# Edge sums of a graph network with the one-hot as the stationary operand, and what moves to VectorE and GpSimd with it

## The chip, the cores and the metric

The kernel runs on one core of a Trainium2 chip (trn2). The metric is the device time of one execution in microseconds. The engines are TensorE (PE in the rows; PEld its weight loads), VectorE (DVE), ScalarE (ACT), GpSimd (POOL) and SP, which here only issues DMAs (SPq in the rows).

## The reference

Two graph layers over 6250 nodes with 128 features and 200,000 edges, sorted by destination, with 16 attributes each. Cut to what matters:

```python
h = relu(layernorm(x))
x = x + L0(h)                     # two gcn convolutions over the edges, each: product, segment sum, layernorm
h = relu(layernorm(x))
# L1:
e = relu(bn(edge_attr @ ee_w1 + ee_b1)) @ ee_w2 + ee_b2      # one message per edge
agg_edge = segment_sum(e, dst, 6250)                         # sum of messages by destination
h = h + agg_edge
z = h + segment_sum(h[src], dst, 6250)
z = relu(bn(z @ mlp_w1 + mlp_b1)); z = relu(bn(z @ mlp_w2 + mlp_b2))
x = x + z
```

## The kernel before, in words

**Neighbour sums as a dense product.** An early stage counts, for each pair of nodes, the edges between them, and writes the counts to DRAM as bytes. Each of the three sums over neighbours (two of L0, one of L1) is then a product of this count matrix with the node table. `dense_pass(layer, groups)` does it: 17 groups of columns, each in 8 pieces of 6 or 7 source slices, so 136 chunks. Per chunk ScalarE converts bytes to fp32r (`ring`, three buffers, L1184 in layer 0 and L1187 in the others) and TensorE runs 12 or 14 matmuls of 368 columns (`add_chunk`, L1264), with the node table split into a high part and a rest (`parts`). After 8 chunks VectorE adds the group's bank to `acc` (`add_group`, L1194).

**A pass's opening.** In the first 8 chunks each piece of the node table comes from DRAM into `table` (two buffers, `load_table`, L1120); ScalarE writes the high part (L1169), VectorE subtracts for the rest (L1228).

**Edge messages beside it.** The messages before their second product do not depend on the node layers, so they are computed in the first two passes, one edge group per chunk. A group is 4 steps; a step is one tile of 256 edges against one window of `EWIN` = 64 destination nodes. 782 tiles and 98 windows give 879 steps and 220 groups. Per group e:
- SP loads the attributes of 4 tiles, chosen by cells read from `tile_row` (`load_features`, L1139, two buffers).
- TensorE multiplies by the edge weights into banks 2 to 5 (`feature_products`, L1274).
- ScalarE takes the relu of all 1024 columns into `edge_msg` (L1176).
- VectorE makes a one-hot of the destination against the window, 8 x 64 columns (`make_onehot`, L1200).
- TensorE sums the messages: `edge_msg` is the weight, the one-hot of 64 columns moves, in fp32 (`sum_messages`, L1286, 8 matmuls that the profile shows as 16 records). The result is features by nodes, in bank 6 or 7.
- VectorE adds the 4 results of 64 columns to `acc_edge` at a column read from `wcol_row` (`add_sums`, L1214).

**Order.** It is written out by hand, by chunk number n. TensorE: chunk n, sums of group n - 1, products of group n. ScalarE: relu of group n - 3, conversion of chunk n. VectorE: one-hot of group n - 2, adds of group n - 4. SP: features of groups 0 and 1 among the first two table pieces, then the other six pieces, then one group of features after the other, each when the products of the group two before are done. Each `nc.Block()` ends in a barrier of all engines.

**Around the passes.** `gcn_nodes` multiplies by the layer's weights, adds a bias row and normalizes; `add_edges` multiplies `acc_edge` by the second edge weight and adds it to the nodes; `start_layer` turns the nodes by 50 transposes in 13 quads, ScalarE copying each out (L777).

## Time and profile before

| | |
|---|---|
| median of 3 runs | 3020.91 us (3020.25 to 3021.78) |
| the profiled execution's own time | 3023.17 us |
| its span, first to last instruction | 3021.4 us |
| mean granted TensorE clock | 0.895 of full speed |
| TensorE busy | 2090.9 us |
| VectorE busy | 1507.1 us |
| ScalarE busy | 1501.1 us |
| GpSimd busy | 172.1 us |

The times of the rows are from the profiled execution, counted from the span's start. Dense pass 0 runs from about 1135 to 1753 us, pass 1 from about 1842 to 2418 us, pass 2 from about 2580 to 2880 us. Busy times are sums over the whole span; a matmul's record is longer than its share of the engine, as matmuls are pipelined.

### The profile page before, as it was taken

What the parts mean: (1) busy time and instruction counts of PE and PEld (TensorE: products, weight loads), DVE (VectorE), ACT (ScalarE), POOL (GpSimd) and SP (SyncE); (2) the same over time, 40 slices, a digit from 0 to 9 for tenths busy, and PEclk for the clock granted to TensorE, in tenths of its full rate; (3) what the DMA queues carried; (4) which work ended last, traced back from release to release, by engine and by line L of the source; (5) the groups of instructions that cost most, each with busy time, mean ns of one, the idle gap of its engine ahead of it and who ended that gap; (6) DMA issues with size and microseconds to landing.
All of it is one profiled execution on the core that took longest, in us unless ns stands there. A gap on an engine that the chain in (4) does not pass through costs nothing. (4 is left out here: it accounts for less than half of the span.)

```text
span 3021.4 us, 49343 instructions
## 1 busy us (share of the span) xinstructions
PE 2090.9 (69%) x15249; PEld 1822.6 (60%) x15251; DVE 1507.1 (50%) x4011; ACT 1501.1 (50%) x1737; POOL 172.1 (6%) x98
## 2 busy tenths in 40 slices
PE   3841245555555556999999943999999922499961
PEld 1420133333333336999999943999999912499941
DVE  5974589999999982333333251333333056100001
ACT  0000101234566665666666723666666900599970
POOL 1584100000000000000000000000000010000000
PEclk9975589999999997999999976999999966799985
DMA  3321100011112224222222204222222220443303
GB/s 111 128 82 54 53 7 22 35 46 49 65 71 79 80 84 146 78 78 78 78 78 79 73 3 149 78 78 78 78 78 78 95 69 23 172 157 134 148 1 85
DMA packets 134266, 238.54 MB, mean 79 GB/s; under 512 B 24287, under 2 KB 109894, under 8 KB 127555
## 3 DMA queue, kind: packets, MB, share of 16 engines
q1 hardware_dynamic: 126580, 226.69, 21.5%
q0 software_dynamic: 7504, 9.47, 1.1%
q8 instruction: 108, 1.77, 0.2%
q14 instruction: 74, 0.61, 0.1%
HBM read 179.94 MB, written 56.06 MB: 78 GB/s over the span
## 5 line engine op out<-in xcount | busy, mean ns | idle before, releaser
L1264 PE MATMUL bank<-ring,parts 128*128 128x368 f32 x4998 | 909.3, 337 | 95.1 <-ACT ring L1187 75.3
L1264 PEld LDWEIGHTS bank<-ring,parts 128*128 128x128 f32 x4998 | 838.3, 190 | 124.6 <-issue 98.3
L1012 PE MATMUL bank<-hot_key,hot_low 128*128 128x400 bf16 x1968 | 405.0, 352 | 335.2 <-DVE hot_key L1031 285.4
L1031 DVE TENSOR_SCALAR hot_key<-key_iota,key_steps,worth_steps 128x400 bf16<-128x400 bf16 x1968 | 599.5, 379 | 0.0
L1187 ACT ACTIVATE ring<-raw 128x2208 fp32r<-128x2208 uint8 (+1 forms) x272 | 556.5, 2080 | 12.6 <-DMA raw<-counts 9.5
L1012 PEld LDWEIGHTS bank<-hot_key,hot_low 128*128 128x128 bf16 x1968 | 275.4, 145 | 465.3 <-issue 437.1
L1286 PEld LDWEIGHTS bank<-onehot,edge_msg 128*128 128x128 f32 x3520 | 427.0, 193 | 8.2 <-ACT edge_msg L1176 8.2
L1200 DVE TENSOR_TENSOR onehot<-node_iota,dst_steps 128x512 f32<-128x512 f32 x220 | 152.3, 692 | 555.0 <-PE bank L1286 554.9
L1286 PE MATMUL bank<-onehot,edge_msg 128*128 128x64 f32 x3520 | 421.2, 273 | 7.6 <-ACT edge_msg L1176 7.6
L1176 ACT ACTIVATE edge_msg<-bank 128x1024 f32<-128x1024 f32 x220 | 225.8, 1026 | 369.2 <-PE bank L1274 369.2
L960 ACT ACTIVATE staged<-bank 128x400 uint16<-128x400 f32 x391 | 196.2, 502 | 427.1 <-PE bank L1012 417.5
L1184 ACT ACTIVATE ring<-raw 128x2208 fp32r<-128x2208 uint8 (+1 forms) x136 | 282.3, 2076 | 6.6 <-DMA raw<-counts 5.7
L1214 DVE TENSOR_TENSOR acc<-acc,bank 128x64 f32 x880 | 192.9, 219 | 111.6 <-PE bank L1286 12.7
L962 ACT ACTIVATE bank<-empty 128x400 f32<-128x400 bf16 x391 | 197.7, 506 | 0.0
L1194 DVE TENSOR_TENSOR acc<-acc,bank 128x368 f32<-128x368 f32 x51 | 27.3, 535 | 340.1 <-PE bank L1264 339.9
L1027 DVE TENSOR_TENSOR hot_low<-low_iota,low_steps 128x1024 bf16<-128x1024 bf16 x246 | 168.8, 686 | 13.5 <-PE bank L1012 9.2
L1274 PE MATMUL bank<-edge_w,attr_ring 17*128 17x128 f32 x3520 | 161.9, 298 | 16.6 <-DMA attr_ring<-in_attr_tiles 16.6
L1274 PEld LDWEIGHTS bank<-edge_w,attr_ring 17*128 17x128 f32 x3520 | 119.6, 187 | 32.5 <-DMA attr_ring<-in_attr_tiles 17.9
L1400 POOL TENSOR_TENSOR edge_bias<-rows,indeg 125x6400 f32<-125x6400 f32 x1 | 10.9, 10885 | 2089.8 <-POOLq L113 2089.8
L196 ACT ACTIVATE stat<-stat 125x50 f32<-125x50 f32 x2 | 0.5, 244 | 233.9 <-DVE stat L188 233.9
L1228 DVE TENSOR_TENSOR parts<-table_sb,parts 128x768 fp32r<-128x768 f32 (+1 forms) x24 | 23.4, 975 | 127.9 <-ACT parts L1169 127.9
L1421 PE MATMUL bank<-mats,acc 128*125 128x128 f32 x100 | 16.9, 344 | 92.4 <-PEq L1339 88.5
(215 smaller groups left out, 1129.3 us busy)
## 6 DMA issues: line engine op xcount, KB each, us to landing
raw<-counts SPq DMA_DIRECT2D x51, 2300.0 KB, 8.4
counts<-staged SPq DMA_DIRECT2D x97, 400.0 KB
attr_ring<-in_attr_tiles SPq DMA_DIRECT2D x880, 16.0 KB, 1.7
feat<-in_edge_attr SPq DMA_DIRECT2D x20, 625.0 KB
table<-nodes SPq DMA_DIRECT2D x3, 3125.0 KB
table_sb<-table SPq DMA_DIRECT2D x18, 384.0 KB, 3.5
nodes<-in_x SPq DMA_DIRECT2D x1, 3125.0 KB
x_rows<-in_x SPq DMA_DIRECT2D x1, 3125.0 KB
```

The lines of the kernel that those rows point to most:

```text
L960: nc.scalar.activation(staged[:, half, k], unit_banks(n), ACT.Copy).then_inc(s_staged, 1)
L962: nc.scalar.activation(unit_banks(n + UNITRING - 1), empty[:], ACT.Copy).then_inc(s_clear, 1)
L1012: last = nc.tensor.matmul(flat_banks[:, bass.ds(at, BLOCK)], hot_low[:, h, :, k], hot_key[:, h, k, :], start=False, stop=False, skip_group ...
L1027: v.tensor_tensor(hot_low[:, h], low_iota[:], low_steps[:, bass.ds(first_step, BATCH)].unsqueeze(1) .broadcast_to([P, P, BATCH]), ALU.is_e ...
L1031: last = v.tensor_scalar(hot_key[:, h, k, :], key_iota[:], key_steps[:, bass.ds(i * (2 * BATCH) + (h * BATCH + k), 1)], worth_steps[:, bas ...
L1176: nc.scalar.activation(edge_msg[:].rearrange("p r c d -> p r (c d)"), banks[:, 2:6, 0:2 * DIM], ACT.Relu).then_inc(s_msg, 1)
L1184: nc.scalar.activation(to, src, ACT.Copy, accum_out=found[:, n:n + 1])\
L1187: nc.scalar.activation(to, src, ACT.Copy).then_inc(s_acts, 1)
L1214: v.tensor_tensor(part, part, bank[6 + e % 2][:, r * EWIN:(r + 1) * EWIN], ALU.add).then_inc(s_adds, 1)
L1264: last = nc.tensor.matmul(bank[g % 2][:, 0:GCOLS], parts[:, at + s, part, :], ring[:, n % CRING, s, :], start=(k == s == part == 0), stop= ...
L1274: last = nc.tensor.matmul(banks[:, 2 + r, c * DIM:(c + 1) * DIM], attr_ring[rows_here, e % 2, c * P:(c + 1) * P], edge_w4[rows_here, :], s ...
L1286: last = nc.tensor.matmul(bank[6 + e % 2][:, r * EWIN:(r + 1) * EWIN], edge_msg[:, r, c, :], onehot[:, e % 2, 2 * r + c, :], start=(c == 0 ...
```

## The change

- `EWIN` is 128: 49 windows, 830 steps, 208 groups. The first pass takes 92 of them, the second 116.
- In the edge sums the one-hot (128 columns) is the weight, in fp32r. The messages move: ScalarE writes the relu rounded to fp32r, VectorE writes what is missing from it (`low_parts`), and both lie side by side, 256 columns. The result is nodes by features, with the two parts' sums side by side.
- VectorE joins the two parts of a group into `tile_sums` (two buffers) with a copy and an add (`join_sums`); GpSimd adds the 4 joined sums of 128 x 128 to `acc_edge`, at a column it reads from `wcol_row`.
- `acc_edge` is then nodes by features, so a new block `turn_edges` transposes its 49 windows before `add_edges`.
- SP issues the features of groups 0 to 7 between the pieces of the node table. The cells (`wcol_row`, `tile_row`) are read back at the start of each pass rather than once in the prelude.
- Seven parameter rows are loaded in `gcn_nodes` rather than in the first block (in each layer four).

```diff
 WINDOWS = NODES // WINDOW
-EWIN = 64
+EWIN = 128
...
-        "L1_gnn_ee_b1", "L1_gnn_ee_g1", "L1_gnn_ee_bb1", "L1_gnn_ee_b2")
+ROWS = ("L1_gnn_ee_b1", "L1_gnn_ee_g1", "L1_gnn_ee_bb1")
...
-                sp.dma_start(wcol_row[:], wcol_dram.rearrange("j p -> (j p)").unsqueeze(0)).then_inc(s_back, 16)
-                sp.dma_start(tile_row[:], tile_dram.rearrange("j p -> (j p)").unsqueeze(0)).then_inc(s_back, 16)
                 sp.dma_start(unit_row[:], unit_dram.rearrange("j p -> (j p)").unsqueeze(0)).then_inc(s_back, 16)
...
                 attr_ring = sb(f"attr_ring{layer}", [P, 2, SUPER], F32, tail)
-                onehot = sb(f"onehot{layer}", [P, 2, 2 * GROUP, EWIN], F32, tail)
-                edge_msg = sb(f"edge_msg{layer}", [P, GROUP, 2, DIM], F32, tail)
+                onehot = sb(f"onehot{layer}", [P, 2, 2 * GROUP, EWIN], F32R, tail)
+                edge_msg = sb(f"edge_msg{layer}", [P, GROUP, 2, 2, DIM], F32R, tail)
+                tile_sums = sb(f"tile_sums{layer}", [P, 2, GROUP, DIM], F32, tail)
+                wcol_row = sb(f"wcol_row{layer}", [1, EDGE_GROUPS * GROUP], I32, tail)
+                tile_row = sb(f"tile_row{layer}", [1, EDGE_GROUPS * GROUP], I32, tail)
                 s_attr = [sem(f"s_attr{h}_{layer}") for h in range(2)]
...
+            def message(part, half):
+                return edge_msg[:, 2 * half:2 * half + 2, :, part, :]
+
+            def products(half):
+                return banks[:, 2 + 2 * half:4 + 2 * half, 0:2 * DIM].rearrange("p r (c d) -> p r c d", c=2)
+
+            summed = banks[:, 6:8, :].rearrange("p b (r q d) -> p (b r) q d", r=2, q=2)
 
...
                             sp.wait_ge(s_ones, 1)
+                            sp.wait_ge(s_cells, 32)
                         if e >= 2:
                             sp.wait_ge(s_prod, e - 1)
...
+                        if groups:
+                            cells = slice(groups[0] * GROUP, (groups[-1] + 1) * GROUP)
+                            for row, cells_of in ((wcol_row, wcol_dram), (tile_row, tile_dram)):
+                                sp.dma_start(row[:], cells_of.rearrange("j p -> (j p)")[cells].unsqueeze(0))\
+                                    .then_inc(s_cells, 16)
                         for k in range(NP):
...
                             load_table(k)
                             if k < 2:
                                 load_raw(k)
-                                if groups:
-                                    load_features(k)
+                            if groups:
+                                load_features(k)
                         for n in range(CHUNKS_HERE):
-                            if 2 <= n < EDGE_GROUPS:
+                            if NP <= n < EDGE_GROUPS:
                                 load_features(n)
...
                                 act.wait_ge(s_prod, e + 1)
-                                nc.scalar.activation(edge_msg[:].rearrange("p r c d -> p r (c d)"),
-                                                     banks[:, 2:6, 0:2 * DIM], ACT.Relu).then_inc(s_msg, 1)
+                                for h in range(2):
+                                    nc.scalar.activation(message(0, h), products(h), ACT.Relu).then_inc(s_msg, 1)
...
 
-                    def add_sums(e):
-                        at = groups[e] * GROUP
-                        dve.reg_load(col_regs, wcol_row[0:1, at:at + GROUP])
+                    def join_sums(e):
+                        if e >= 2:
+                            dve.wait_ge(s_adds, (e - 1) * GROUP)
                         dve.wait_ge(s_sums, e + 1)
-                        for r in range(GROUP):
-                            col_at = dve.snap(col_regs[r], min_val=0, max_val=(EWINS - 1) * EWIN)
-                            part = acc_edge[:, bass.ds(col_at, EWIN)]
-                            if e or r:
-                                dve.wait_ge(s_adds, e * GROUP + r)
-                            v.tensor_tensor(part, part, bank[6 + e % 2][:, r * EWIN:(r + 1) * EWIN],
-                                            ALU.add).then_inc(s_adds, 1)
+                        v.tensor_copy(tile_sums[:, e % 2], summed[:, :, 1, :]).then_inc(s_low_sums, 1)
+                        dve.wait_ge(s_low_sums, e + 1)
+                        v.tensor_tensor(tile_sums[:, e % 2], tile_sums[:, e % 2], summed[:, :, 0, :],
+                                        ALU.add).then_inc(s_joined, 1)
+
+                    def low_parts(e):
+                        for h in range(2):
+                            dve.wait_ge(s_msg, 2 * e + h + 1)
+                            v.scalar_tensor_tensor(message(1, h), products(h), 0.0, message(0, h), ALU.max,
+                                                   ALU.subtract).then_inc(s_rest, 1)
...
+                            if 0 <= n - 3 < EDGE_GROUPS:
+                                low_parts(n - 3)
                             if 0 <= n - 2 < EDGE_GROUPS:
                                 make_onehot(n - 2)
-                            if 0 <= n - 4 < EDGE_GROUPS:
-                                add_sums(n - 4)
+                            if 0 <= n - 3 < EDGE_GROUPS:
+                                join_sums(n - 3)
                         if layer == 0:
...
+                if groups:
+                    @block.gpsimd
+                    def _(pool):
+                        with pool.If(is_sorted(pool) > 0):
+                            col_regs = [pool.alloc_register(f"edge_col{layer}_{k}") for k in range(GROUP)]
+                            pool.wait_ge(s_cells, 32)
+                            for e in range(EDGE_GROUPS):
+                                pool.reg_load(col_regs, wcol_row[0:1, e * GROUP:(e + 1) * GROUP])
+                                pool.wait_ge(s_joined, e + 1)
+                                for r in range(GROUP):
+                                    col_at = pool.snap(col_regs[r], min_val=0, max_val=(EWINS - 1) * EWIN)
+                                    part = acc_edge[:, bass.ds(col_at, EWIN)]
+                                    if e or r:
+                                        pool.wait_ge(s_adds, e * GROUP + r)
+                                    nc.gpsimd.tensor_tensor(part, part, tile_sums[:, e % 2, r, :], ALU.add).then_inc(s_adds, 1)
 
...
                     def sum_messages(e):
-                        pe.wait_ge(s_msg, e + 1)
                         pe.wait_ge(s_hot, e + 1)
-                        if e >= 2:
-                            pe.wait_ge(s_adds, (e - 1) * GROUP)
+                        pe.wait_ge(s_rest, 2 * e + 2)
+                        if e >= 1:
+                            pe.wait_ge(s_joined, e)
                         for r in range(GROUP):
                             for c in range(2):
-                                last = nc.tensor.matmul(bank[6 + e % 2][:, r * EWIN:(r + 1) * EWIN],
-                                                        edge_msg[:, r, c, :], onehot[:, e % 2, 2 * r + c, :],
+                                last = nc.tensor.matmul(summed[:, r], onehot[:, e % 2, 2 * r + c, :], edge_msg[:, r, c],
                                                         start=(c == 0), stop=(c == 1))
                         last.then_inc(s_sums, 1)
...
+                    dve.wait_ge(s_par, 64)
...
+                @block.sync
+                def _(sp):
+                    for k, n in enumerate((f"L0_gnn_b{layer + 1}", f"L0_gnn_g{layer + 1}", f"L0_gnn_be{layer + 1}",
+                                           "L1_gnn_ee_b2")):
+                        sp.dma_start(node_rows[:, k, :], A[n].unsqueeze(0).broadcast_to([WINDOW, DIM])).then_inc(s_par, 16)
+                    if layer == 1:
...
+        def turn_edges():
+
+            s_turned, s_back = sem("s_edges_turned"), sem("s_edges_back")
+            turns = [(n, range(4 * n, min(4 * n + 4, EWINS))) for n in range(-(-EWINS // 4))]
+            with nc.Block() as block:
+                @block.tensor
+                def _(pe):
+                    with pe.If(is_sorted(pe) > 0):
+                        for n, ws in turns:
+                            if n >= 4:
+                                pe.wait_ge(s_back, n - 3)
+                            for q, w in enumerate(ws):
+                                last = nc.tensor.transpose(bank[4 + n % 4][:, q * EWIN:(q + 1) * EWIN],
+                                                           acc_edge[:, w * EWIN:(w + 1) * EWIN], ident[:])
+                            last.then_inc(s_turned, 1)
+
+                @block.scalar
+                def _(act):
+                    with act.If(is_sorted(act) > 0):
+                        for n, ws in turns:
+                            act.wait_ge(s_turned, n + 1)
+                            nc.scalar.activation(acc_edge[:, ws[0] * EWIN:(ws[-1] + 1) * EWIN],
+                                                 bank[4 + n % 4][:, 0:len(ws) * EWIN], ACT.Copy).then_inc(s_back, 1)
...
-        FIRST_PART = CHUNKS_ALL - 18
+        FIRST_PART = 92
...
             if layer == 1:
+                turn_edges()
                 add_edges(nodes, edge_bias)
             start_layer(layer + 1, nodes)
```

Three places in the program's order. VectorE in the steady part of a pass, before (a group's one-hot, the cells' read, the four adds):

```order
L1200 TENSOR_TENSOR onehot<-node_iota,dst_steps 128x512
L1207 TENSOR_LOAD wcol_row
L1214 ISA
L1214 TENSOR_TENSOR acc<-acc,bank 128x64
L1214 ISA
L1214 TENSOR_TENSOR acc<-acc,bank 128x64
L1214 ISA
L1214 TENSOR_TENSOR acc<-acc,bank 128x64
L1214 ISA
L1214 TENSOR_TENSOR acc<-acc,bank 128x64
```

and after (L1231 the low parts of group n - 3, L1214 the one-hot of n - 2, L1223 and L1225 the joining of n - 3):

```order
L1231 SCALAR_TENSOR_TENSOR edge_msg<-bank,edge_msg 128x4x128 x2
L1214 TENSOR_TENSOR onehot<-node_iota,dst_steps 128x1024
L1223 COPY tile_sums<-bank 128x512
L1225 TENSOR_TENSOR tile_sums<-tile_sums,bank 128x512
L1231 SCALAR_TENSOR_TENSOR edge_msg<-bank,edge_msg 128x4x128 x2
```

The adds into `acc_edge` have left VectorE, and its five instructions per group now stand between TensorE's products and TensorE's sums.

TensorE in the same place, before and after (a chunk, a group's sums, the next group's products, the next chunk):

```order
L1264 MATMUL bank<-ring,parts 128x368 x12
L1286 MATMUL bank<-onehot,edge_msg 128x64 x8
L1274 MATMUL bank<-edge_w,attr_ring 128x128 x8
L1264 MATMUL bank<-ring,parts 128x368 x12
L1286 MATMUL bank<-onehot,edge_msg 128x64 x8
```

```order
L1299 MATMUL bank<-ring,parts 128x368 x12
L1321 MATMUL bank<-edge_msg,onehot 128x256 x8
L1309 MATMUL bank<-edge_w,attr_ring 128x128 x8
L1299 MATMUL bank<-ring,parts 128x368 x12
L1321 MATMUL bank<-edge_msg,onehot 128x256 x8
```

The order is the same; the sums are of 256 columns in place of 64.

SP in a pass's opening, before, from the load of the features of group 1 on (L1120 and L1149 pieces of the table, L1139 features):

```order
L1139 DMA attr_ring<-in_attr_tiles 16x256
L1120 DMA table_sb<-table 128x6x128 x5
L1149 DMA table_sb<-table 106x128
L1120 DMA table_sb<-table 128x5x128
L1136 TENSOR_LOAD tile_row
L1138 ISA
L1139 DMA attr_ring<-in_attr_tiles 16x256
```

and after, from the same place (L1128 a piece of the table, L1148 features):

```order
L1148 DMA attr_ring<-in_attr_tiles 16x256
L1128 DMA table_sb<-table 128x6x128
L1145 TENSOR_LOAD tile_row
L1147 ISA
L1148 DMA attr_ring<-in_attr_tiles 16x256
L1147 ISA
L1148 DMA attr_ring<-in_attr_tiles 16x256
L1147 ISA
L1148 DMA attr_ring<-in_attr_tiles 16x256
L1147 ISA
L1148 DMA attr_ring<-in_attr_tiles 16x256
L1128 DMA table_sb<-table 128x6x128
```

Six table pieces stood in one run; now four feature loads, which wait for earlier products, stand between each two.

## Rows read from the trace of the kernel before

**Rows 1.** the page of the whole kernel: span and busy time of each engine

```profile
span 3021.4 us, 49343 instructions
...
PE 2090.9 (69%) x15249; PEld 1822.6 (60%) x15251; DVE 1507.1 (50%) x4011; ACT 1501.1 (50%) x1737; POOL 172.1 (6%) x98
```

**Rows 2.** waits, 1200 to 1700 us: waiter, releaser, total us, times, longest

```profile
DVE onehot L1200 <- PE bank L1286: 286.6, 108, 3.8
```

**Rows 3.** timeline, one round of pass 1: start us, duration us, instructions

```profile
2004.14 1.89 PE L1286 MATMUL bank<-onehot,edge_msg 128*128 128x64 f32 x16
...
2005.96 0.73 PE L1274 MATMUL bank<-edge_w,attr_ring 17*128 17x128 f32 x16
2006.07 0.69 DVE L1200 TENSOR_TENSOR onehot<-node_iota,dst_steps 128x512 f32<-128x512 f32 x1 [2.67 <-PE bank L1286]
...
2006.62 2.28 PE L1264 MATMUL bank<-ring,parts 128*128 128x368 f32 x12
2006.68 1.30 DVE L1214 TENSOR_TENSOR acc<-acc,bank 128x64 f32 x4
2006.76 1.03 ACT L1176 ACTIVATE edge_msg<-bank 128x1024 f32<-128x1024 f32 x1 [1.62 <-PE bank L1274]
...
2008.74 1.89 PE L1286 MATMUL bank<-onehot,edge_msg 128*128 128x64 f32 x16
```

**Rows 4.** timeline, ends of pass 0 and rounds without edges of pass 1

```profile
1713.63 0.73 PE L1274 MATMUL bank<-edge_w,attr_ring 17*128 17x128 f32 x16
...
1753.12 0.54 DVE L1194 TENSOR_TENSOR acc<-acc,bank 128x368 f32<-128x368 f32 x1 [3.23 <-PE bank L1264]
...
2358.49 55.16 ACT L1187 ACTIVATE ring<-raw 128x2208 fp32r<-128x2208 uint8 x27
```

**Rows 5.** timeline of pass 0's opening, and a DMA row of the page

```profile
1141.05 1.88 SPq L1139 DMA_DIRECT2D attr_ring<-in_attr_tiles  x4
...
1151.99 0.73 PE L1274 MATMUL bank<-edge_w,attr_ring 17*128 17x128 f32 x16
...
1157.03 0.83 ACT L1169 ACTIVATE parts<-table_sb 128x768 fp32r<-128x768 f32 x1
...
1157.88 0.96 DVE L1228 TENSOR_TENSOR parts<-table_sb,parts 128x768 fp32r<-128x768 f32 x1 [1.20 <-ACT parts L1169]
...
1192.92 0.73 PE L1274 MATMUL bank<-edge_w,attr_ring 17*128 17x128 f32 x16
...
table_sb<-table SPq DMA_DIRECT2D x18, 384.0 KB, 3.5
```

**Rows 6.** groups of instructions by form, VectorE: busy us, mean ns, idle before

```profile
L1361 DVE SCALAR_TENSOR_TENSOR nodes<-bank,dinv,rows 125x128 f32<-125x128 f32 x100 | 28.1, 344 | 11.5 <-PE bank L1347 10.5
...
L1431 DVE TENSOR_TENSOR nodes<-nodes,bank 125x512 f32<-125x512 f32 x12 | 8.2, 687 | 6.2 <-PE bank L1421 6.1
...
L446 DVE COPY acc<-bank 128x512 f32<-128x512 f32 x8 | 5.5, 692 | 15.6 <-PE bank L393 15.6
```

**Rows 7.** the same view, ScalarE's copies in start_layer

```profile
L777 ACT ACTIVATE acc<-bank 128x500 f32<-128x500 f32 x36 | 20.5, 586 | 66.3 <-PE bank L769 65.1
```

**Rows 8.** timeline: GpSimd's instructions, and VectorE's product beside one

```profile
0.25 0.10 POOL L1575 MEMSET const-float32-0.0<- 128x1 f32 x1 [0.25 <-issue]
...
163.36 2.90 POOL L572 TENSOR_TENSOR feat<-feat,pilot 125x1280 f32<-125x1280 f32 x1 [0.22 <-DMA feat<-in_edge_attr]
...
174.55 6.83 DVE L203 TENSOR_TENSOR spare<-nodes 125x6400 f32<-125x6400 f32 x1
175.62 8.50 POOL L572 TENSOR_TENSOR feat<-feat,pilot 125x1280 f32<-125x1280 f32 x1
...
2420.66 10.88 POOL L1400 TENSOR_TENSOR edge_bias<-rows,indeg 125x6400 f32<-125x6400 f32 x1 [2089.77 <-POOLq L113]
```

**Rows 9.** timeline: one of SP's loads of a parameter row, first block

```profile
24.52 0.43 SPq L265 DMA_DIRECT2D rows<-in_L_gnn_ee_b  x1
```

**Rows 10.** busy us of PE, PEld, DVE, ACT, POOL; granted clock; DMA share, GB/s

```profile
500.00:600.00 100.00, 54.65 (x272) 37.61 (x270) 98.94 (x303) 27.72 (x62) 0.00 (x0) 0.98 0.08 30
```

58 lines of the change are left out of this document (29 added, 29 removed).

## The prediction

> **What bounds the kernel now.** I read the page first: 3021.4 us of span, TensorE busy 69%, and neither VectorE nor ScalarE above 50% [rows 1]. That is an average over stages with different limits, so I went to the waits of the stretch 1200 to 1700 us, inside dense pass 0. VectorE waits there 108 times for the edge sums of TensorE, 286.6 us in all [rows 2]: 108 rounds in 500 us, 4.63 us each, and in each the other engines wait for TensorE. The timeline of one round shows it [rows 3]: TensorE runs the edge sums (from 2004.14), the feature products (from 2005.96, 0.66 us to the next), the 12 chunk matmuls (from 2006.62) and starts over 4.6 us after it began. The sums take 1.8 us of that, the chunk 2.1. ScalarE works 1.03 + 2.04 us [rows 3, 4], VectorE 0.69 + 1.31 us. So a round with an edge group is bound by TensorE, with VectorE more than half idle. A round without one is bound by ScalarE's conversion: 27 of them in 55.16 us, 2.04 us each [rows 4]. Before this steady state each pass has an opening: from the first feature products (1151.99) to the sixth (1192.92) 40.9 us pass, 8.2 a round [rows 5]. From there to the last (1713.63) it is 112 rounds, 4.65 us each, and 39 us more to the pass's end at about 1753 [rows 4, 5].
>
> **The change, part by part.**
>
> *Number of groups.* Windows of 128 nodes give 782 + 49 - 1 = 830 steps, 208 groups, where 220 were. Dense pass 0 takes 92 (118 before), pass 1 takes 116 (102). Both still run 136 chunks, so past the sixth products 86 + 110 = 196 edge rounds stand where 112 + 96 = 208 did, and 64 rounds without edges where 52 did.
>
> *TensorE's sums.* The 16 passes of fp32 with 64 moving columns become 8 of fp32r with 256. The chunk's matmuls are such ones with 368 columns: 2.1/12 = 0.175 us at most. Scaled to 256 that is 0.12, so 0.95 us for 8 in place of 1.8. TensorE's round: 2.1 + 0.66 + 0.95 = 3.7 us.
>
> *VectorE.* It loses four adds (1.31 us) and gains four instructions of 512 columns out of PSUM, and its one-hot doubles. Prices: 0.687 us for such an add, 0.692 for such a copy [rows 6]; the one-hot 0.69 + 512 columns at 1.04 ns (0.687 against 0.54 for 368 columns [rows 4, 6]) = 1.22. Together 3 x 0.687 + 0.692 + 1.22 = 3.97. Instructions that do not need each other overlap by 0.08 us (the one-hot lasts 0.69 but the next starts 0.61 later [rows 3]), at four joints -0.32; the add that needs the copy waits 0.04: 3.69. The chunk group's add, 0.54 us once in 8, makes 3.76. The new low parts are of the form that costs 0.344 us for 128 columns out of PSUM [rows 6], 0.06 above a plain add of that size: 3.88. So VectorE, not TensorE, is full. The loop through the engines is as long: sums 0.95, products 0.73, two relus of 512 on ScalarE (0.586 for 500 [rows 7]) 1.2, a low part 0.69, hand-overs 0.2, 3.8 us. ScalarE itself needs 1.2 + 2.04 and is covered, and its first relu half lets VectorE begin early.
>
> *GpSimd and the shared reads.* Four adds of 128x128 per group, each waiting for the one before. The trace has no add that small: between 0.39 us (1280 columns in 2.90 us, so 0.29 for 128, plus the 0.10 of a one-column memset) and 1.1 us (the line through 2.90 for 1280 and 10.88 for 6400) [rows 8]. I take 0.45: the shape of the 1280-column row is nearer, and the 6400-column one reads two broadcasts. With some 0.15 us between them, as VectorE had between its chained adds (four of 0.22 in 1.31), that is 2.4 us a group, hidden with two buffers, since joining waits for the group two back. But the adds are not free for VectorE: a GpSimd add begun at 175.62 lasted 8.50 us instead of 2.90, and ended 2.7 us after VectorE's product of two SBUF tensors did [rows 8]. The new one-hot reads two SBUF tensors for 1.2 us a round; if a GpSimd add is under way it may wait for it, 0 to 0.6 us. GpSimd gets the joined sums 1.4 us before the next one-hot's turn and works 2.4, so they meet in most rounds. I add 0.3, half an add to one: 4.2 us a round, ends 3.85 and 4.6. The Trainium skill says the same as a rule (SBUF — State Buffer, Who interferes with whom): a VectorE instruction with two SBUF inputs and a GpSimd instruction that reads SBUF exclude each other, whole instruction by whole instruction; the 8.50 us row agrees, in one direction only. [...]
>
> *Steady sum.* 196 x 4.2 = 823 against 208 x 4.65 = 967: -144. Twelve more plain rounds: 26 more in pass 0, where I take 2.07, 14 fewer in pass 1 at 2.04: +25.
>
> *The openings.* SP now issues each layer's table pieces with the features between them, and features k wait for products k - 2. So piece e + 3 leaves only after products e, and ScalarE's relu of e stands behind the conversion of piece e + 3. One turn: four feature issues 1.88, piece to landing 3.5, conversion 0.83, subtraction 0.96 (relus beside it), two low parts 1.3, sums 0.95, products 0.73: 10.2 us [rows 5, 3]. TensorE, two thirds idle, will fall to its lower clock in part, so 11. Five turns are 55 against 40.9, +14, and 1 for the cells that SP must fetch first: +15 a pass, +30 (ends 0 and +40).
>
> *The rest.* Turning the edges: 13 quads, paced by ScalarE's copies of 0.55 to 0.6 us [rows 7] = 7.5, plus the first quad, a block's ends and the branch: +10.5, uncovered, since VectorE waits at the block's end. The node rows: four issues of 0.43 and a landing before VectorE's first step, +2 in each layer. Seven issues fewer in the first block, whose end SP's list sets: 7 x 0.43 = -3 [rows 9]. Two fewer readbacks later: 0, VectorE's tail covers them.
>
> *Sum.* -144 + 25 + 30 + 10.5 + 4 - 3 = -77 against the profiled execution's 3023.2 us, which is 2.3 above the median of the runs: **2945 us** at the median.
>
> **Rivals.**
> 1. *Nothing collides.* GpSimd's adds fall beside the PSUM readers. Then 3.9 us a round, -59: 2886. For: only one of five VectorE instructions reads two SBUF tensors. Against: the overlap in time above.
> 2. *They collide more,* an add's length and the engine's restart each round, 4.4 to 4.55: 2985 to 3013.
> 3. *GpSimd becomes the bound (slower).* At 1.1 us an add plus 0.15, a group takes 5.0 us, and joining waits for it: 196 x 0.8 = +157, 3100. It decides from 4.59 us a round, which is an add of 1.0 us. For: the line through the two sizes. Against: the 2.90 us row leaves 0.29 for 128 columns and the memset shows 0.10 of fixed cost.
> 4. *TensorE's clock falls* to 1.2 GHz because it now waits every round: its 3.7 us become 7, +550. Against: from 500 to 600 us VectorE was the bound, TensorE busy 55%, and the granted clock 0.98 [rows 10].
> 5. *The openings stay as they were,* -30: 2915, inside the range.
>
> **How the numbers follow.** Forecast 0.52 (its own range 2915 to 2975), rival 1 0.20, rival 2 0.13, rival 3 0.10, rival 4 0.03, nothing gained 0.02. A round's length moves the time by 19.6 us per 0.1 us, so 3.9 to 4.45 with the openings' ends gives 2880 to 3005; outside lie rivals 3 and 4 and a part of 2. A change under 0.2% (6 us) is about what these runs cannot tell from none. Faster by more 0.85, within it 0.03, slower 0.12.
>
> **What the profile after would show.** Right: VectorE over 90% busy in the middle of pass 0 and the granted clock near 1.0; a round near 4.2 us; TensorE waiting for the low parts on VectorE; one-hots recorded at over 1.22 us, or starting late, when a GpSimd add runs; five turns of some 11 us at each pass's start, with ScalarE waiting for the table's DMA. Wrong: GpSimd near 100% busy and joining waiting for it; a clock of 0.5; sums of over 1.5 us; a turning block much over 11 us.

## The result, and the profile after

| | before | after |
|---|---|---|
| median of 3 runs | 3020.91 us (3020.25 to 3021.78) | 2999.71 us (2996.39 to 3000.0) |
| the profiled execution's own time | 3023.17 us | 2996.39 us |

The ratio is 0.9926, with a 95% interval of 0.9904 to 0.9949: 21 us at the median, 27 us between the profiled executions. The forecast was 76 and 77. So the sign was right and the time lies inside the range, but some 50 us of the expected gain are missing. The page of the kernel after (its span, and the busy time of each engine) answers to [rows 1], and the waits of 1200 to 1700 us (waiter, releaser, total us, times, longest) to [rows 2]:

```profile
span 2994.2 us, 46289 instructions
...
PE 1972.9 (66%) x13251; PEld 1646.3 (55%) x13252; DVE 1977.0 (66%) x3951; ACT 1507.1 (50%) x1946; POOL 690.4 (23%) x930
```

```profile
DVE tile_sums L1223 <- PE bank L1321: 22.8, 60, 3.0
...
DVE edge_msg L1231 <- ACT edge_msg L1191: 16.4, 11, 2.7
PE bank L1309 <- DMA attr_ring<-in_attr_tiles: 16.0, 10, 2.8
```

VectorE's 286.6 us of waiting are gone: it waits 22.8 us for the sums. But TensorE now waits 10 times for the attributes; before, in the same 500 us, it waited three times for them, 1.7 us in all:

```profile
PE bank L1274 <- DMA attr_ring<-in_attr_tiles: 1.7, 3, 0.7
```

The timeline after shows a usual round (from 1281.84) and such a waiting one after it (start us, duration us, instructions; it answers to [rows 3]):

```profile
1278.88 0.36 SPq L1135 DMA_DIRECT2D raw<-counts  x1
...
1280.21 6.60 SPq L1148 DMA_DIRECT2D attr_ring<-in_attr_tiles  x8
...
1281.44 0.46 POOL L1285 TENSOR_TENSOR acc<-acc,tile_sums 128x128 f32 x1 [0.18 <-POOL acc L1285]
1281.66 1.33 DVE L1214 TENSOR_TENSOR onehot<-node_iota,dst_steps 128x1024 fp32r<-128x1024 f32 x1
...
1281.84 1.19 PE L1321 MATMUL bank<-edge_msg,onehot 128*128 128x256 f32 x8
1282.09 1.22 POOL L1285 TENSOR_TENSOR acc<-acc,tile_sums 128x128 f32 x1 [0.18 <-POOL acc L1285]
...
1282.96 0.73 PE L1309 MATMUL bank<-edge_w,attr_ring 17*128 17x128 f32 x16
...
1283.14 0.69 DVE L1223 COPY tile_sums<-bank 128x512 f32<-128x512 f32 x1
...
1283.62 2.29 PE L1299 MATMUL bank<-ring,parts 128*128 128x368 f32 x12
...
1283.86 0.69 DVE L1225 TENSOR_TENSOR tile_sums<-tile_sums,bank 128x512 f32<-128x512 f32 x1
1284.47 1.28 DVE L1231 SCALAR_TENSOR_TENSOR edge_msg<-bank,edge_msg 128x512 fp32r<-128x512 f32 x2
...
1285.85 1.18 PE L1321 MATMUL bank<-edge_msg,onehot 128*128 128x256 f32 x8
...
1288.78 0.73 PE L1309 MATMUL bank<-edge_w,attr_ring 17*128 17x128 f32 x16 [1.74 <-DMA attr_ring<-in_attr_tiles]
```

From sums to sums the usual round takes 4.01 us, less than the 4.2 of the forecast. VectorE's five instructions fill it. TensorE's three take 1.12 + 0.66 + 2.23 between starts and nearly fill it: its chunk took 2.12 before [rows 3], so some 0.1 us of the 2.23 is a wait for the low parts. The products due at 1286.97, one round after 1282.96, start at 1288.78. Their attributes were issued from 1280.21 on, 1.3 us after the 2.3 MB of counts (`raw`). The time from issue to landing of the attributes in 1250 to 1550 us after the change:

```profile
DMA to landing us min/median/max: 1.5/1.7/7.2
```

The same view of the kernel before ends at 3.2 us, but the two can't be compared: the view finds a landing for a part of the loads only, and before for none of those that were issued right behind a counts load. The section on e7 comes back to this.

One in eight rounds meets the wait (4.8 to 6.9 us in pass 0), and three of pass 0's ten such rounds are followed by another long one. One pair begins at 1384.27: TensorE waits 1.88 us for the attributes and then works at its lower clock level, 1.2 GHz, so that the next round takes 7.13 us (two lines of the timeline, then a window: busy us of PE, PEld, DVE, ACT, POOL; granted clock; DMA share; GB/s):

```profile
1390.22 1.24 PE L1309 MATMUL bank<-edge_w,attr_ring 17*128 17x128 f32 x16 [1.88 <-DMA attr_ring<-in_attr_tiles]
1391.39 4.66 PE L1299 MATMUL bank<-ring,parts 128*128 128x368 f32 x14
```

```profile
1390.00:1396.00 6.00, 5.78 (x31) 5.55 (x32) 2.42 (x3) 3.11 (x4) 1.82 (x4) 0.51 0.04 11
```

The wait of 1.74 us shown above had no such sequel: the round from 1288.78 takes 4.14 us. All rounds together, from the sixth products to the last, take 4.39 us in the mean in pass 0 and 4.38 in pass 1, against 4.65 before.

The ends of pass 0's opening, of its edge rounds and of the pass (answering to [rows 4, 5]):

```profile
1148.10 0.73 PE L1309 MATMUL bank<-edge_w,attr_ring 17*128 17x128 f32 x16
...
1210.00 1.24 PE L1309 MATMUL bank<-edge_w,attr_ring 17*128 17x128 f32 x16
...
1587.51 0.73 PE L1309 MATMUL bank<-edge_w,attr_ring 17*128 17x128 f32 x16
...
1679.46 0.54 DVE L1208 TENSOR_TENSOR acc<-acc,bank 128x368 f32<-128x368 f32 x1 [2.70 <-PE bank L1299]
```

The opening takes 61.9 us (61.6 in pass 1) where it took 40.9. One of its turns:

```profile
1159.85 1.24 PE L1309 MATMUL bank<-edge_w,attr_ring 17*128 17x128 f32 x16
...
1161.61 1.83 SPq L1148 DMA_DIRECT2D attr_ring<-in_attr_tiles  x4
...
1163.50 0.42 SPq L1128 DMA_DIRECT2D table_sb<-table  x1
...
1166.81 0.84 ACT L1183 ACTIVATE parts<-table_sb 128x768 fp32r<-128x768 f32 x1 [8.28 <-DMA table_sb<-table]
1167.56 1.07 ACT L1191 ACTIVATE edge_msg<-bank 128x512 fp32r<-128x512 f32 x2
1167.68 0.96 DVE L1244 TENSOR_TENSOR parts<-table_sb,parts 128x768 fp32r<-128x768 f32 x1 [6.32 <-ACT parts L1183]
...
1168.56 1.28 DVE L1231 SCALAR_TENSOR_TENSOR edge_msg<-bank,edge_msg 128x512 fp32r<-128x512 f32 x2
...
1169.95 2.05 PE L1321 MATMUL bank<-edge_msg,onehot 128*128 128x256 f32 x8 [4.95 <-issue]
...
1171.92 1.24 PE L1309 MATMUL bank<-edge_w,attr_ring 17*128 17x128 f32 x16
```

It is the loop that the forecast described: features, table piece, conversion with the relu behind it, subtraction with the low parts behind it, sums, products, 12.07 us from products to products. The sums take 2.05 us here and 1.19 in the usual round, the products 1.24 and 0.73: TensorE, idle for 5 us just before, is at its lower clock level of 1.2 GHz. The windows of the opening, of pass 0's edge rounds and of 500 to 600 us (columns as above) show a clock of 0.64 in the first, 0.97 in the second with VectorE 89% busy, and 1.00 in the third, where TensorE is busy 53% beside a full VectorE, as in [rows 10]:

```profile
1148.00:1210.00 62.00, 33.51 (x183) 29.43 (x181) 24.24 (x31) 22.07 (x28) 7.29 (x16) 0.64 0.15 41
```

```profile
1210.00:1588.00 378.00, 357.59 (x3135) 317.00 (x3134) 335.62 (x442) 270.86 (x344) 217.44 (x343) 0.97 0.25 85
```

```profile
500.00:600.00 100.00, 53.09 (x272) 37.39 (x270) 100.00 (x306) 28.89 (x64) 0.00 (x0) 1.00 0.07 29
```

The groups of instructions give the new operations' prices, of which [rows 6 to 8] had only near relatives: a low part takes 683 ns, and an add and a one-hot (busy us, mean ns, idle before):

```profile
L1285 POOL TENSOR_TENSOR acc<-acc,tile_sums 128x128 f32 x832 | 518.3, 623 | 1495.5 <-DVE tile_sums L1225 1382.4
...
L1214 DVE TENSOR_TENSOR onehot<-node_iota,dst_steps 128x1024 fp32r<-128x1024 f32 x208 | 276.6, 1330 | 0.0
```

Two places lie outside the passes (timelines): the node block's first VectorE step, which waits for its parameter rows, and VectorE's first step behind the turning block.

```profile
1682.79 2.97 PE L1382 MATMUL bank<-mats,acc 128*125 128x128 f32 x16 [3.24 <-PEq L113]
...
1684.10 0.33 SPq L1436 DMA_DIRECT2D node_rows<-in_L_gnn_ee_b  x1
1688.70 1.39 DVE L1397 SCALAR_TENSOR_TENSOR nodes<-bank,dinv,node_rows 125x128 f32<-125x128 f32 x5 [8.46 <-DMA node_rows<-in_L_gnn_ee_b]
```

```profile
2515.14 6.83 DVE L1492 TENSOR_TENSOR nodes<-nodes,edge_bias 125x6400 f32<-125x6400 f32 x1 [9.75 <-PEq L1455]
```

**The ledger of the profiled executions**, by these marks in both traces: edge rounds 859 us against 967 (-108, forecast -144); the two openings 123.5 against 81.7 (+42, forecast +30); plain rounds +23 (forecast +25); node rows +3.8 in layer 0 and +5.9 in layer 1, +10 (forecast +4); turning +9 (forecast +10.5); the first products 3.9 earlier (forecast 3, the cells' fetch apart), and 1 more at pass 1's start. The sum is -27, as measured. The edge rounds include the stretches at the lower clock.

### The profile page after: what moved, and what is told of

The parts are those of the page before. It is cut to its first block and busy times, and to the rows that moved or that the text cites. A ratio compares the mean times of both kernels' runs of the same rounds, so it can differ in the third digit from the quotient of the medians.

```text
span 2994.2 us, 46289 instructions
## 1 busy us (share of the span) xinstructions
PE 1972.9 (66%) x13251; PEld 1646.3 (55%) x13252; DVE 1977.0 (66%) x3951; ACT 1507.1 (50%) x1946; POOL 690.4 (23%) x930
## 5 line engine op out<-in xcount | busy, mean ns | idle before, releaser
L1299 PE MATMUL bank<-ring,parts 128*128 128x368 f32 x4998 | 926.6, 342 | 95.8 <-ACT ring L1201 76.2
L1299 PEld LDWEIGHTS bank<-ring,parts 128*128 128x128 f32 x4998 | 858.9, 194 | 125.0 <-issue 101.4
L1285 POOL TENSOR_TENSOR acc<-acc,tile_sums 128x128 f32 x832 | 518.3, 623 | 1495.5 <-DVE tile_sums L1225 1382.4
L1201 ACT ACTIVATE ring<-raw 128x2208 fp32r<-128x2208 uint8 (+1 forms) x272 | 558.5, 2085 | 11.8 <-DMA raw<-counts 9.5
L1191 ACT ACTIVATE edge_msg<-bank 128x512 fp32r<-128x512 f32 x416 | 226.1, 596 | 255.3 <-PE bank L1309 255.3
L1321 PE MATMUL bank<-edge_msg,onehot 128*128 128x256 f32 x1664 | 255.2, 298 | 67.1 <-issue 53.4
L1231 DVE SCALAR_TENSOR_TENSOR edge_msg<-bank,edge_msg 128x512 fp32r<-128x512 f32 x416 | 266.8, 683 | 39.0 <-ACT edge_msg L1191 39.0
L1321 PEld LDWEIGHTS bank<-edge_msg,onehot 128*128 128x128 f32 x1664 | 222.2, 197 | 111.7 <-issue 111.7
L1214 DVE TENSOR_TENSOR onehot<-node_iota,dst_steps 128x1024 fp32r<-128x1024 f32 x208 | 276.6, 1330 | 0.0
L1223 DVE COPY tile_sums<-bank 128x512 f32<-128x512 f32 x208 | 143.9, 692 | 63.3 <-PE bank L1321 58.2
L1225 DVE TENSOR_TENSOR tile_sums<-tile_sums,bank 128x512 f32<-128x512 f32 x208 | 143.0, 687 | 7.1
```

The source lines that it names most:

```text
L1191: nc.scalar.activation(message(0, h), products(h), ACT.Relu).then_inc(s_msg, 1)
L1201: nc.scalar.activation(to, src, ACT.Copy).then_inc(s_acts, 1)
L1214: v.tensor_tensor(onehot[:, e % 2], node_iota[:, 0:EWIN].unsqueeze(1).broadcast_to([P, 2 * GROUP, EWIN]), dst_steps[:, at:at + GROUP, :].r ...
L1231: v.scalar_tensor_tensor(message(1, h), products(h), 0.0, message(0, h), ALU.max, ALU.subtract).then_inc(s_rest, 1)
L1285: nc.gpsimd.tensor_tensor(part, part, tile_sums[:, e % 2, r, :], ALU.add).then_inc(s_adds, 1)
L1299: last = nc.tensor.matmul(bank[g % 2][:, 0:GCOLS], parts[:, at + s, part, :], ring[:, n % CRING, s, :], start=(k == s == part == 0), stop= ...
```

## The experiments

All ratios are against the kernel before, on the same chip as the experiment; the change itself has 0.9926. A difference of ratios of 0.001 is 3 us.

**The opening's order (e1).** In the first eight chunks alone, the edge work goes ahead of the table work on two engines:

```diff
+ act.wait_ge(s_prod, e + 1)                  # ScalarE: the relu of group n - 3, now ahead of
+ ... ACT.Relu
  if g == 0: act.wait_ge(s_table[...]); ...   # the conversion of piece n
...
+ if g == 0 and 0 <= n - 3 < EDGE_GROUPS:     # VectorE: ahead of the subtraction
+     low_parts(n - 3)
```

> The changed kernel with one order swapped in a pass's first 8 chunks: ScalarE takes the relu of group n - 3 before it converts table piece n, and VectorE the low parts before it subtracts piece n. Theory (the opening turns through the table's DMA: products e, four feature issues, piece e + 3, its conversion, and only then the relu of e): the loop no longer holds the DMA, five opening rounds fall from 61.9 us to 30 to 35 us, both passes together -55 us, about 2945. Rival (the opening is long because TensorE is at its lower clock there, its matmuls twice as slow): waiting for the DMA stays hidden or moves, the rounds stay at 10 us or more, -20 us or less, 2980 or above.

Measured: 2944.47 us, ratio 0.976 (0.9742 to 0.9778). The openings are 38.9 and 37.9 us, 46.7 together less than in the change, where 30 to 35 us each were expected. The shortest turn of pass 0, from products at 1157.17 to products at 1162.79, no longer holds a table piece:

```profile
1157.17 1.24 PE L1311 MATMUL bank<-edge_w,attr_ring 17*128 17x128 f32 x16
...
1162.79 0.73 PE L1311 MATMUL bank<-edge_w,attr_ring 17*128 17x128 f32 x16
```

The other four take 6.7 to 9.0 us. The next one still holds a piece: ScalarE waits 4.66 us for it until 1164.22, converts it and a chunk, and reaches the relu at 1167.00. So the turns of 12 us come from the place of the relu and the low parts behind a piece that was itself issued behind a wait for products. With SP's interleaving kept, e1's openings are a little shorter than the 40.9 us of before; e6 below shows that its waits still cost 9 us an opening.

**Three attribute buffers (e2).**

```diff
-                attr_ring = sb(..., [P, 2, SUPER], F32, tail)
+                attr_ring = sb(..., [P, 3, SUPER], F32, tail)
...
-                            sp.wait_ge(s_prod, e - 1)
+                            sp.wait_ge(s_prod, e - 1 if e < NP else e - 2)
...
-                            if n % NP == NP - 2 and n // NP + 2 < GROUPS:
+                            if n % NP == NP - 1 and n // NP + 2 < GROUPS:
                                 load_raw(n // NP + 2)
```

> The changed kernel with three buffers for the edge attributes in place of two, and a raw load issued one place later in SP's list, behind the features of the eighth group of each eight. The opening waits as before. Theory (every eighth round is 5 to 7 us because the features issued 1.3 us after a 2.3 MB raw load land behind it, up to 7.2 us later): the eighth rounds fall to about 4.1, the mean round from 4.38 to 4.1 us, 196 x 0.28 = -50 us, about 2948. Rival (the long rounds come from the group's own extra work, the 7-slice piece, the chunk group's add and a full VectorE): they stay, less than -10 us.

The two rows of cells share one tensor here, as in e5 and e6, which the cut above leaves out.

Measured: 2944.35 us, ratio 0.9753 (0.9736 to 0.9771). Rounds take 4.10 us in both passes; the openings stay at 61.5. In 1250 to 1550 us TensorE waits for no attributes, though they land up to 6.9 us after their issue, nearly as late as in the change. The late features were worth 0.28 us a round, 55 us in all. A part of that is the clock behind the waits: in pass 0's rounds it was granted at 0.97 in the change and is at 0.99 here. The third buffer doesn't remove the delay, it covers it. The place of the counts load was not tried without the buffer; the features behind it are still issued 1.34 us after it.

**What makes the features late: the place in the queue, or the bytes (e11, e12).** e11 issues the counts loads from ScalarE's queue at the same point of the program:

```diff
-                            if n % NP == NP - 2 and n // NP + 2 < GROUPS:
-                                load_raw(n // NP + 2)
...
+                                if k == NP - 1 and g + 2 < GROUPS:
+                                    act.wait_ge(s_acts, (g + 1) * NP)
+                                    act.dma_start(raw[:, g % 2], counts[...]).then_inc(s_raw[g % 2], 16)
```

> The changed kernel with the counts loads from the third on issued from ScalarE's queue in place of SyncE's, at the same point of the program and with the two attribute buffers unchanged. If the features are late because they stand behind the counts load in one queue's order, they now land in their usual 1.7 us and the eighth rounds go down to some 4.1: -0.28 x 196 = -55 us, ratio 0.975, 2943 us. If they are late because the 2.3 MB occupy the DMA engines, whichever queue they come from, nothing changes: ratio 0.99 to 0.995.

Measured: 2990.18 us, ratio 0.9905 (0.9888 to 0.9922). The intervals of e11 and of the change overlap. Features land up to 7.5 us after their issue and TensorE waits as before:

```profile
1279.52 0.33 ACTq L1202 DMA_DIRECT2D raw<-counts  x1
...
1289.27 0.73 PE L1311 MATMUL bank<-edge_w,attr_ring 17*128 17x128 f32 x16 [1.59 <-DMA attr_ring<-in_attr_tiles]
```

The order within one queue is not the cause. e12 leaves everything in its place and shrinks the load:

```diff
-                        sp.dma_start(raw[:, g % 2], counts[:, g * GWIN * BLOCK:(g + 1) * GWIN * BLOCK])
+                        wide = GWIN * BLOCK // (8 if g >= 2 else 1)
+                        sp.dma_start(raw[:, g % 2, 0:wide], counts[:, g * GWIN * BLOCK:g * GWIN * BLOCK + wide])
```

> The changed kernel in which each counts load from the third on brings only the first eighth of its columns, 0.29 MB in place of 2.3 (the rest of the product then works on counts of an earlier group: that part of the result is left out). Same queue, same place, same issues, two attribute buffers. If the features wait because the 2.3 MB fill the DMA engines for some 7 us, they now land in 1.7 to 2.7 us and the eighth rounds fall to the usual length: rounds of mean 4.10, -0.28 x 196 = -55 us, ratio 0.975, 2943 us. If the wait comes from the place of the load in SyncE's list (its own issue, a wait for ScalarE that stands ahead of the features), the size changes nothing: ratio 0.990 to 0.995.

Its time, 210419.09 us, says nothing: the kernel compares the counts' total with the number of edges at the end of pass 0, and with stale counts it takes its general path for all that follows. I had overlooked that. Pass 0 itself runs as in the change, and the verdict rests on it: 92 groups, the sixth products at 1208.67, the last at 1561.45, 4.10 us a round. TensorE waits for no attributes, and the longest landing in 1250 to 1550 us is less than half:

```profile
DMA to landing us min/median/max: 1.5/1.6/3.4
```

So the 2.3 MB themselves hold the features up. In the change, a window with such a load (columns as above) shows the DMA engines 69% busy, and 1290 to 1306 us, without one, 8%:

```profile
1278.00:1288.00 10.00, 9.04 (x80) 7.88 (x79) 9.45 (x13) 7.38 (x10) 6.86 (x10) 1.00 0.69 255
```

The Trainium skill (DMA: Bandwidth & Descriptors, Issuing engines are not separate DMA queues) states that DMAs started by different engines run on the same 16 DMA engines and interleave; e11 agrees, with 7.5 us against 7.2.

**The same buffers in the kernel before (e7).** Three attribute buffers, features of groups 0 to 2 in the opening, the counts load one place later.

> The kernel BEFORE the change, with three attribute buffers and the counts load one place later. Its rounds have a mean of 4.65 at a median of 4.59, so the wait behind the counts load costs it at most 0.06 x 208 = 12 us; theory: ratio 0.995 to 0.999 against before, 3001 to 3014 us, much less than the 50 us that the same edit gives the changed kernel. Rival: the fix is worth the same 50 us there, and the term is not the change's own: ratio 0.983.

Measured: 3009.68 us, ratio 0.9963 (0.9949 to 0.9977). The openings give 9.4 us, the rounds 3 us (4.632 against 4.649 in pass 0). So the wait was worth little before. But the delay was there. In e7's trace the view finds a landing for some of the loads behind a counts load:

```profile
DMA to landing us min/median/max: 1.5/1.8/6.4
```

In the trace of before, a counts load is issued at 1266.37 and the next features at 1268.31:

```profile
1266.37 0.41 SPq L1127 DMA_DIRECT2D raw<-counts  x1
1268.31 0.82 SPq L1139 DMA_DIRECT2D attr_ring<-in_attr_tiles  x2
```

They are wanted two rounds of 4.59 us after 1267.05, at 1276.23, 7.9 us after issue. The semaphore updates kept in that trace put the last landing of such a group 6.8 to 8.7 us after the group's first issue (eight groups in 1250 to 1550 us), so before it was mostly covered, and three times just not. After the change the same two rounds of 4.01 leave 6.8 us (1280.21 to 1286.97), and the same updates put the last landing 7.5 to 9.6 us after the first issue. So the change shortened the cover by 1.2 us. The delay behind the load was there before; it grew by 0.9 us in the mean, with the features issued 1.3 instead of 1.9 us or more after the load.

**GpSimd's adds (e3).** The adds into `acc_edge` and their waits are left out.

> The changed kernel without GpSimd's adds into the edge accumulator: that part of the computation, the sum over tiles, is left out, and joining waits for nothing of GpSimd. Theory (a one-hot lasts 1.33 instead of 1.22 us beside a GpSimd add, but it lies beside TensorE's sums, so VectorE loses little): the one-hot is recorded at 1.22, the common round stays at 3.9 to 4.0 us, 0 to -20 us, 2980 to 3000. Rival (the prediction's price: the collision costs VectorE 0.3 us a round): the round falls to 3.7, -60 us, 2940.

Measured: 2981.7 us, ratio 0.9884 (0.9867 to 0.9901), 13 us less than the change. The usual round falls from 4.01 to 3.94 and the one-hot from 1.33 us to this (1250 to 1550 us; busy, mean ns):

```profile
L1214 DVE TENSOR_TENSOR onehot<-node_iota,dst_steps 128x1024 fp32r<-128x1024 f32 x70 | 85.1, 1216 | 0.0
```

The collision takes 0.11 us of VectorE per group, not the 0.3 of the forecast. It is GpSimd that pays more: an add of 0.46 us alone takes 1.22 when it begins during the one-hot. And TensorE's own three pieces add up to 3.9 us (1.12 + 0.66 + 2.12), so little below 3.94 was to be had, collision or not.

**One buffer for the joined sums (e10).**

```diff
-                        if e >= 2:
-                            dve.wait_ge(s_adds, (e - 1) * GROUP)
+                        if e >= 1:
+                            dve.wait_ge(s_adds, e * GROUP)
...
-                        v.tensor_copy(tile_sums[:, e % 2], ...
+                        v.tensor_copy(tile_sums[:, 0], ...
```

> The changed kernel with one buffer for the joined sums. Theory: the four adds take 4 x 0.62 + 3 x 0.18 = 3.0 us from the join, and the next join's copy wants the buffer 4.01 - 1.38 = 2.6 us after it, so a round becomes 3.0 + 0.1 + 1.4 = 4.5 us where it was 4.01, +0.45 x 196 = +88 us, less what the eighth rounds absorb: 3055 to 3090 us. Rival: VectorE has slack enough and the second buffer is worth nothing: within 10 us.

Measured: 3087.18 us, ratio 1.0232 (1.0215 to 1.0249). The usual round is 4.82 us and VectorE waits for GpSimd in every one of them (1250 to 1550 us):

```profile
DVE tile_sums L1223 <- POOL acc L1285: 55.6, 61, 1.6
```

The second buffer is worth some 90 us. The loop is copy and add 1.42, hand-over to GpSimd 0.25, four adds with their gaps 3.11 (3 x 0.46 + 1.22 + 3 x 0.18 = 3.14), and back 0.04: 4.82, where I had 4.5 with lower prices for the adds and the hand-overs. The late features no longer cost anything (mean 4.84, TensorE waits for none), since the round is long enough to cover them.

**VectorE's order (e9).** The next group's one-hot ahead of the low parts:

```diff
-                            if 0 <= n - 3 < EDGE_GROUPS:
-                                low_parts(n - 3)
                             if 0 <= n - 2 < EDGE_GROUPS:
                                 make_onehot(n - 2)
+                            if 0 <= n - 3 < EDGE_GROUPS:
+                                low_parts(n - 3)
```

> The changed kernel with VectorE's order put back in one respect: one-hot of the next group first, then the message rests, then the joined sums. Theory: the one-hot (1.33 us) no longer lies between the rests and the join, so VectorE waits out the sums (1.15 us plus the hand-overs) in every round: VectorE's round is 1.33 + 1.28 + 1.3 + 0.69 + 0.69 = 5.3 us in place of 4.01, +1.2 us x 196 = +235 less what the eighth rounds absorb, so 3190 to 3235 us. Rival: TensorE's chunk fills the gap and the order is worth nothing: within 10 us of the changed kernel.

Measured: 3177.53 us, ratio 1.0524 (1.0506 to 1.0542), below the 3190 to 3235 us expected: 5.14 us in a usual round where 5.3 was expected, and none of them waits for attributes. VectorE waits out the sums before each copy:

```profile
1302.17 0.69 DVE L1223 COPY tile_sums<-bank 128x512 f32<-128x512 f32 x1 [1.39 <-PE bank L1321]
```

The place of the low parts decides the sign of the whole change.

**The turning block (e4).** The transposes and copies stand at the end of TensorE's and ScalarE's lists in layer 1's node block; the block of their own is gone.

> The changed kernel with the 49 transposes and 13 copies of the edge sums moved out of their own block to the end of TensorE's and ScalarE's lists in the node block of layer 1, where VectorE works and the node rows go to DRAM for 90 us. Theory (the turning block stands uncovered, 9.8 us from VectorE's last node step to the next): -9 to -10 us, about 2990. Rival (it was covered, or its copies then delay what VectorE waits for): 0.

Measured: 2987.16 us, ratio 0.9888 (0.986 to 0.9915). The intervals overlap. In the trace VectorE's idle time ahead of the edge bias is 0.53 us instead of 9.75, and the adds that begin there take 21.5 us to their end instead of 20.5, so some 8 us are gained there. The profiled execution's span is only 2.5 us under the change's: it is the longest of four (2977.7 to 2993.5 us), and pass 1's rounds are 4.41 instead of 4.38, 4 us for 110, at a granted clock of 0.96 instead of 0.98. I take the gain from the trace; the times alone don't show it.

**The bias row alone (e8).** It gets a semaphore of its own, and the other three rows are waited for where they are used.

> The changed kernel with the bias row waited for alone in the node blocks, the other three rows waited for only where they are used. Theory: the four rows land together some 5 us after the block starts, and the first row lands earlier; it gives 2 to 4 us per layer, ratio 0.9926 less 0.0013 to 0.0026, 2986 to 2995 us on the chip of the first runs. Rival: the first row lands as late as the last, and nothing changes.

Measured: 2985.16 us, ratio 0.988 (0.9861 to 0.9898). VectorE starts 3.3 us after the block's first matmul in layer 0 (1681.10 to 1684.41) and 4.1 in layer 1, where it was 5.9 and 7.7. That is 6.2 us, as expected. Another 4 are shorter rounds (4.35 and 4.37), with less time at the lower clock: 0.98 was granted in pass 0's rounds instead of 0.97. The two cover the 9 us between the profiled executions' spans (2994.2 and 2985.2). The rest of the 14 us between the ratios is not explained; the two intervals nearly touch.

**Both causes together, and the best version (e5, e6).** e5 is e1 and e2 in one.

> Both edits together: ScalarE's relu ahead of its piece conversion and VectorE's low parts ahead of the subtraction in the first eight chunks, and three attribute buffers with the counts load one place later. If the opening's turn and the features behind the counts load are two separate causes, their gains add: alone they gave ratios of 0.976 and 0.9753 where the changed kernel has 0.9926, that is -0.0166 and -0.0173, so 0.9587, some 2892 us (2885 to 2900), openings near 38 us and rounds near 4.10. If the two overlap (the opening now loses time that the ring's wait for the third products costs), 2905 to 2925.

Measured: 2898.2 us, ratio 0.9593 (0.9577 to 0.9609), against 0.9587 from the sum. The two causes are separate and add. e6 adds e4, e8, and in the opening features may run three groups ahead.

> The two edits, with the opening's features free to run three groups ahead, and besides the transposes back to node rows moved into the node block of layer 1 and the bias row waited for alone in both node blocks. Additive: 2892 from the two edits, -10 for the turning block's idle time, -4 to -9 for the node rows, so 2872 to 2882 us. If the moved transposes and the row wait gain nothing, as e4 half suggests (-11 measured there), 2888 to 2895.

Measured: 2857.78 us, ratio 0.9462 (0.9445 to 0.948), 14 us better than the additive bound. The freed features shorten the openings once more, from 37.1 and 37.8 us in e5 to 28.8 and 27.5, 18.6 us that were left out of the expectation. This version beats both kernels: 163 us under before, and some 140 under the change.

## Why the prediction came out as it did

- **What bounded before, and that it moves.** Right. VectorE is full in the new round and TensorE nearly, and GpSimd is not the bound: an add is 0.46 us as estimated (0.45), 0.18 between two (0.15). Rivals 3 and 4 are out; the clock is 0.97 in pass 0's edge rounds, and past the first rounds it falls there only behind some of the waits for attributes, which rival 4 did not have. e10 shows that rival 3 is one buffer away.
- **TensorE's sums, 0.95 us.** Too low: 8 matmuls of 256 columns take 1.12 from start to start, 0.14 each. With the chunk at 2.12 TensorE's round is 3.9, not 3.7. Rival 1's 3.9 was about its floor.
- **The steady sum, 196 x 4.2.** This is the step that failed, and it failed by a term it lacked. Its own terms gave 4.2 and e2 measures 4.10, so they were 20 us too dear in all: the collision was 37 us too dear (0.11 a round against 0.3), the other terms somewhat too cheap. But it took the attributes to be covered since they were so before, and did not ask how long the cover would be in a shorter round beside the 8.6 us counts load. That wait, with the lower clock behind some of them, is 0.28 us in the mean round, 55 us. The net is 36 us of the missing 50. Rival 2's time, 2985 to 3013, was met by rounds of 4.38 in the mean, but not by its cause.
- **The openings, turns of 11 us.** The mechanism was right and the size was off: four turns of 11.8 to 12.3 and one of 13.6 are 61.9 against 56, so 12 us for both passes. The sums and products at the lower clock (2.05 + 1.24 for 0.95 + 0.73) are 1.6 us of a turn, and I had allowed 0.8 for it.
- **The node rows, +2 each.** Too low by half and more, +3.8 and +5.9: the wait is for the last of four rows, 4.6 us after its issue in layer 0.
- **Turning +10.5, plain rounds +25, the first block -3.** Measured 9, 23 and about -4.
- **The collision on shared reads.** The direction was right and the size was off, since the forecast did not ask how much of an add is left when the one-hot begins. In the usual round it is 0.24 us (the add from 1281.44 ends at 1281.90, the one-hot begins at 1281.66), and the one-hot takes 1.33 instead of 1.22. In rounds with the chunk group's add it is 0.42 (an add from 1265.61 to 1266.06, a one-hot from 1265.64) and the one-hot takes 1.50. So a one-hot grows by what is left of the add, less 0.14 us. The other way, the add from 1282.09 ends 0.32 us after the one-hot, its 0.46 less 0.14. The Trainium skill (SBUF — State Buffer, Who interferes with whom) states that the pair's shared port is an exclusive lock, and that a VectorE instruction with two SBUF inputs contends with a GpSimd one that reads SBUF. The trace agrees, in both directions.
- **Two sums of the forecast** do not come out of their own numbers. Rounds of 3.9 us with the openings' low end give 2856, not the range's lower end of 2880; and TensorE's 3.7 us at half the clock are 7.4, not rival 4's 7. Neither bears on the forecast.

Open: where the rest of e8's gain comes from, and why some waits for attributes are followed by the lower clock and others of like length are not. The order of features before the change (groups from 2 on after all table pieces) was not tried with the new kernel: the low parts of group 2 stand ahead of the piece that those features would wait for.

## What to carry to other kernels

A double buffer's cover is a number of rounds, not a time: whoever shortens the round must hold the new cover (here 6.8 us) against the time to the last landing behind the largest transfer (here 7.5 to 9.6 us from the first issue), not against the median of 1.7 us. What a collision on a shared port costs is read from how much of the other engine's instruction is left when one begins, not from its length. In an opening that shares engines with steady work, follow one turn through all queues and put first what other engines wait for; here two such exchanges and a buffer gave 100 us where the change itself gave 21. An order of instructions can outweigh every operation saved: the place of one pair was worth 180 us.

## What was not expected of the hardware

- Transfers of 16 KB issued 1.3 us after one of 2.3 MB landed up to 7.2 us later instead of 1.7, and up to 7.5 us when the large one came from another engine's queue; with 0.29 MB in its place the longest was 3.4.
- A wait of TensorE of 1.88 us for such a transfer was followed by 6 us at a granted clock of 0.51, and by a round of 7.13 us where 4.01 is usual.
- When a GpSimd add and a VectorE comparison of two SBUF tensors met, each waited for the other's end, less 0.14 us: the add went from 0.46 to 1.22 us, and the comparison from 1.22 to 1.33 us with 0.24 us of an add left, and to 1.50 with 0.42 left.
- With TensorE idle for 5 of 12 us in an opening's turn, the granted clock of the opening was 0.64 and the edge sums took 2.05 us instead of 1.19; in e1, with turns of 7.8 us, it was 0.76.
